# Second norms of an adaLN block: the feature sum by two accumulating matmuls, without GpSimd's addition of the two halves

### What is the reference?

```python
def _layernorm(x, axis=-1, eps=1e-05):
    m = jnp.mean(x, axis=axis, keepdims=True)
    v = jnp.var(x, axis=axis, keepdims=True)
    return (x - m) / jnp.sqrt(v + eps)
...
    h = _layernorm(x, axis=-1) * (1 + ca) + sa          # the first norm
    x = x + ga * _L0_attn_ref(h, ...)                   # 16 heads, rotary positions, causal
    h = _layernorm(x, axis=-1) * (1 + cb) + sb          # the second norm
    x = x + gb * _L0_ffn_ref(h, ...)
    return x
```

### Which lines change?

The rule for `direct` is widened from two norms to five: all second norms, and the first norm of batch 0. For the second norms of batches 0, 1 and 2 GpSimd returns at once from both sum steps (mean and variance), and TensorE takes the direct branch, with one matmul for each half and a wait for that half. The norms that still go through GpSimd are the first norms of batches 1, 2 and 3, and their wait counts them by `b`.

```diff
@@ class Norm
-                self.direct = self.L in (0, 2 * B - 1)
+                self.direct = b == 0 or shift == SB
@@ TensorE, norm_step
                 elif step < 2:
                     u, bank = uses.next()
                     pe.wait_ge(t_free, u - 1)
-                    pe.wait_ge((ln_summed, ln_varsum)[step], norm.L)
+                    pe.wait_ge((ln_summed, ln_varsum)[step], norm.b)
                     nc.tensor.matmul(bank[:, :], ones_d[:, :], norm.sum, start=True, stop=True).then_inc(t_full, 1)
```

### Where does the old version spend its time?

The page is one execution under the profiler, slowest core; times in us unless marked ns, Lnnn a source line. Parts: engine busy times, 40 slices in busy tenths (PEclk is TensorE's granted clock), DMA queues, the critical chain, the costliest instruction groups (busy, mean ns, idle before and its releaser), DMA issues.

```text
span 779.2 us, 14471 instructions
## 1 busy us (share of the span) xinstructions
PE 723.9 (93%) x4552; PEld 440.3 (57%) x4552; DVE 615.0 (79%) x1420; ACT 593.6 (76%) x1356; POOL 575.3 (74%) x457
## 2 busy tenths in 40 slices
PE   6879999999969999999999999999999999989865
PEld 4345566666536666566546666566546666646422
DVE  4589899999788999898648999898528999866345
ACT  4379899999738899797638899797619899766336
POOL 1699989998668789797567889797818889781204
PEclk8799999999999999999999999999999999999978
DMA  8342444333203222122113222122113222210000
GB/s 320 86 136 59 134 120 122 82 86 95 66 13 83 55 66 58 42 62 74 42 41 80 58 65 58 42 62 48 42 41 82 66 57 55 53 31 1 28 0 27
DMA packets 31866, 53.38 MB, mean 69 GB/s; under 512 B 5297, under 2 KB 8369, under 8 KB 31793
## 3 DMA queue, kind: packets, MB, share of 16 engines
q1 hardware_dynamic: 31792, 52.48, 25.7%
HBM read 16.81 MB, written 2.10 MB: 24 GB/s over the span
## 4 chain that ended last, share of the span: by engine, by line
PE 65%; DVE 13%; POOL 8%; issue 7%; ACT 5%; DMA 2%; POOLq 0%; DVEq 0%; SPq 0%; ACTq 0%
PE t_bank L1080 13%; PE q_bank L1080 13%; PE k_bank L1080 13%; PE ctx_bank L1080 9%; PE s_bank L1080 8%; PE t_bank L1140 6%; POOL rotated L514 3%; DVE pT_split L859 3%; DVE s_bank L866 2%; POOL rotated L517 2%; DMA x_in<-in_xT 2%; DVE turned L839 1%; DVE prob L851 1%; POOL q_split L534 1%; PE t_bank L1100 1%
## 5 line engine op out<-in xcount | busy, mean ns | idle before, releaser
L517 POOL TENSOR_TENSOR rotated<-rotated,turned 128x512 f32<-128x512 f32 x128 | 181.7, 1419 | 10.0
L514 POOL TENSOR_TENSOR rotated<-swapped,cos_sin 128x512 f32<-128x512 f32 x128 | 165.9, 1296 | 8.8 <-DMA swapped<-biased 8.5
L859 DVE SCALAR_TENSOR_TENSOR pT_split<-t_bank,pT_split 128x512 f16<-128x512 f32 (+1 forms) x192 | 109.5, 597 | 28.7 <-ACT pT_split L623 28.3
L643 ACT ACTIVATE s_bank<-s_bank,neg_max 128x512 f32<-128x512 f32 (+3 forms) x256 | 129.0, 507 | 3.7 <-DVE neg_max L866 3.7
L623 ACT ACTIVATE pT_split<-t_bank 128x512 f16<-128x512 f32 (+1 forms) x192 | 94.0, 523 | 41.1 <-PE t_bank L1140 38.8
L866 DVE CUSTOM_DVE_ANT_0 s_bank<-s_bank,mask 128x512 f32<-128x512 f32 (+3 forms) x256 | 120.2, 513 | 0.0
L534 POOL TENSOR_TENSOR k_split<-rotated,k_split 128x512 f16<-128x512 f32 x64 | 75.0, 1171 | 58.6 <-ACT k_split L637 57.8
L1080 PE MATMUL s_bank<-k_split,q_split 128*128 128x512 f16 (+3 forms) x768 | 114.8, 299 | 0.0
L1080 PE MATMUL ctx_bank<-pT_split,v_split 128*128 128x512 f16 (+3 forms) x768 | 114.8, 299 | 0.0
L1140 PE MATMUL t_bank<-ident,prob 128*128 128x128 f32 x640 | 93.2, 274 | 16.8 <-DVE prob L851 5.2
L1080 PE MATMUL q_bank<-h_split,w_split 128*128 128x512 f16 x384 | 96.3, 388 | 7.2 <-issue 5.2
(11 more groups left out here) (150 smaller groups left out, 1196.1 us busy)
## 6 DMA issues: line engine op xcount, KB each, us to landing
swapped<-biased SPq DMA_DIRECT2D x256, 128.0 KB, 2.3
residual<-in_wqkvT SPq DMA_DIRECT2D x9, 512.0 KB, 6.4
x_in<-in_xT SPq DMA_DIRECT2D x4, 512.0 KB, 4.4
scratch<-in_woT SPq DMA_DIRECT2D x4, 512.0 KB, 4.2
residual<-in_xT SPq DMA_DIRECT2D x4, 512.0 KB, 4.2
out_T<-residual SPq DMA_DIRECT2D x8, 256.0 KB, 2.4
arena<-in_wqkvT SPq DMA_DIRECT2D x3, 512.0 KB, 7.3
prob<-in_wmod SPq DMA_DIRECT2D x1, 1024.0 KB, 10.4
```

What stands on the lines that cost most here:

```text
L514: nc.gpsimd.tensor_tensor(rotated[:, i], swapped[:, i], cos_sin[:, 1], ALU.mult).then_inc(rope_sin, 1)
L517: nc.gpsimd.tensor_tensor(rotated[:, i], rotated[:, i], turned[:, i], ALU.add).then_inc(rope_done, 1)
L643: nc.scalar.activation(s_flat[:, o:o + w], s_flat[:, o:o + w], ACT.Exp, bias=neg_max[:, j % 2, qt:qt + 1], scale=-1.0, accum_out=row_sum[: ...
L859: nc.vector.scalar_tensor_tensor(out=lo, in0=bank[:, 0:t_width(use)], scalar=P_SCALE, in1=hi, op0=ALU.mult, op1=ALU.subtract).then_inc(t_f ...
```

### How fast was the old version?

| | us |
|---|---|
| Median of 3 runs | 783.79 |
| Lowest to highest | 782.53 to 784.60 |
| The profiled execution's own time | 781.01 |
| Its span | 779.2 |
| PE busy (share of the span) | 723.9 (93%) |
| DVE busy | 615.0 (79%) |
| ACT busy | 593.6 (76%) |
| POOL busy | 575.3 (74%) |
| Granted TensorE clock, mean | 0.975 of full speed |

### What was predicted before the run?

The prediction took TensorE to bound the kernel where the change acts: 783.8 us before, plus 5.2 for six added matmuls, less about 1.2 coming back, net 4.0, gives 787.8 us, range 785.0 to 790.5 us.

### Did it help?

Change in run time: +0.94%.

| | before | after |
|---|---|---|
| Median, us | 783.16 (6 runs) | 791.16 (6 runs) |
| Lowest to highest, us | 780.94 to 785.49 | 783.50 to 791.77 |
| The profiled execution's own time, us | 781.01 | 787.02 |
| Its span, us | 779.2 | 785.2 |

The ratio of after to before is 1.0094, with a 95% interval of 1.0051 to 1.0138: slower by 4.0 to 10.8 us, 8.0 by the medians. The median of before takes in three further runs beside those of the earlier table.

A forecast was written before the change was run, and what follows sets the result against it.

The forecast's parts named there:

- TensorE bounds the kernel at the second norms of batches 0, 1 and 2: In the batches' first quads the chain of waits runs between PE groups, with the ones matmul a link, 0.87 us each.
- each added matmul stands on the path: Six added fp32 matmuls, 5.2 to 6.4 us, nearly all on the path, delaying DVE's subtraction and the transposes behind the mean.
- TensorE did not wait for GpSimd's additions at these sums: Outside the chain near 586 us, TensorE doesn't wait for GpSimd's additions, 1.26 us each, so removing them frees no time there.
- the rival by which GpSimd's rotation sets the pace: Heads behind each norm: additions leave the path, 1.26 us in three batches, giving about 780.0 us; faster by over 0.3%: 0.05.
- The price of one added matmul: At the six sums: from 0.87 us in the chain to about 1.1 us, as two in a row took 2.13 us.
- what was said to come back: 1 to 1.5 us regained, about 1.2 us in the sum, from GpSimd's chain in the third stretch and heads behind norms.
- GpSimd's earlier start near 586 us: Third stretch: the addition is a chain link; without it the two rotation steps behind it start up to 1.26 us earlier.
- the full DVE: In the heads after each norm, DVE is nearly as full as PE and may take up a little of the delay.

### Why was the prediction wrong, point by point?

The forecast was 787.8 us, in a range of 785.0 to 790.5 us; the median was 791.16 us. The main cause of the slower time is six fp32 matmuls with the tile of ones that the change put on TensorE's chain: 5.2 us.

**That TensorE bounds the kernel at the second norms of batches 0, 1 and 2, and that each added matmul stands on the path, held.** The link of the chain grew from 0.87 to 1.73 us at each sum, and everything behind it came 0.86 us later; six of them make 5.2 us. With the additions kept and the matmul merely issued twice the kernel was 6.9 us slower, and issued three times 12.5 us slower, so the loss goes with the matmuls.

**That TensorE did not wait for GpSimd's additions at these sums held.** With the additions taken out and no matmul added (each sum then covers only half of the features), the kernel's time was that of before (ratio 1.0011, 0.9986 to 1.0035). The same run answers the rival by which GpSimd's rotation sets the pace and the changed kernel takes about 780.0 us: without the additions nothing got faster.

**The price of one added matmul, put at 0.87 to about 1.1 us, held at its lower end.** The 1.1 us was half of the 2.13 us that the timeline shows for a pair in the last norm. The timeline also counts the start of the first matmul under the work before it: between heads it shows 1.02 us for one matmul and 1.88 us for a pair, so the second costs 0.86 us.

**The step that failed is what was said to come back: 1 to 1.5 us, from GpSimd's earlier start near 586 us, behind the second norm of batch 2, and from heads in which DVE is nearly full.** Neither came back. The chain near 586 us had GpSimd's addition as a link, but with the additions gone and no matmul added, the two heads that follow came no earlier (0.00 us): a second chain, through TensorE, was just as long. And the full DVE, meant to absorb some of the delay, did the opposite in some executions. DVE's own steps of the norm met GpSimd's instructions at another moment and took 0.91 us longer in one batch of the profiled execution of the changed kernel (5.33 instead of 4.42 us for four steps), and the heads there lost 0.91 us. With the matmul issued twice this happened in all three batches, by 1.1, 1.2 and 0.9 us. The opposite was seen too, but small: in three other traces, a second one of the changed kernel among them, the heads behind the second norm of batch 2 came 0.3 us earlier. What did come back in the profiled execution, 1.5 us near 700 us, was a stretch at full clock where before had a granted clock of 0.89, which the prediction didn't name.

By the Trainium skill, "SBUF — State Buffer", section "Who interferes with whom", a VectorE instruction with two SBUF inputs contends with a GpSimd one that reads SBUF, and the one that comes second waits for the other. The trace agrees for the low part of the norm (two SBUF inputs): 0.75 us when it began first, and GpSimd's instruction then 1.74 instead of 1.16 us; 1.65 us when GpSimd's began first.

Without the 1.2 us said to come back, 783.8 plus 5.2 would have given 789.0 us, inside the range; the measured median lies 0.7 us above the range. The 2.2 us from 789.0 us to the median are a loss for which the prediction had no term, and what they are made of stays open: part may be these collisions, part the scatter of executions. The executions of the changed kernel spread over 783.5 to 792.6 us, and its two profiled ones took 787.02 and 785.86 us, 4.1 and 2.9 us less than the medians of their series, so no trace shows what the longer ones lost. The nearest is the longest execution with the matmul issued twice (790.83 us), which was profiled: beside the sums it lost 3.7 us in the heads with the three collisions and 1.0 us in a stretch at the lower clock. The 5.2 us lie inside the interval of the first measurement of the change (4.0 to 10.8 us) and just under that of the second (5.6 to 11.6 us). With DVE's norm steps made light in both kernels the change cost 4.6 us (about 1.5 to 7.7), which points to the collisions but doesn't prove their share.

### What carries over to other kernels?

Six additions on an engine that nobody waited for at these sums cost nothing here, and moving them to the engine that carries the chain cost their full time there: 0.86 us for every fp32 matmul of 128x512. Before counting a shortened link as gain, ask whether a second chain of nearly the same length runs beside it; to know, take the link out and leave the rest. When VectorE and GpSimd are both busy, shifting one engine by a microsecond can also change which of their instructions meet. Here such places lost 0.9 to 1.4 us each or nothing, and the largest gain was 0.3 us. And a trace is one execution: set its own time beside the median before reading the whole loss from it.

### What did the runs show of the hardware?

A DVE instruction over 128x512 with two SBUF inputs took 0.74 us by itself. Where a GpSimd tensor_tensor was running as it began, it took what was left of that one, by the profile's spans, plus about 0.55 us: 0.87 us with 0.32 us left, 1.34 with 0.79, 1.80 with 1.25. With under 0.2 us left it took the 0.74 us. A lighter DVE instruction with one SBUF tensor as input (tensor_scalar, 128x512, fp32 to fp16) took 0.47 us, and 1.47 us beside a GpSimd instruction in one place.

After a stop of TensorE of 5.20 us the granted clock of the same 7 us was 0.78, 0.54, 0.56 and 0.76 in four executions (of before, of the changed kernel, of the one with neither additions nor added matmuls, and of the changed kernel again). The two executions of the changed kernel lost 3.29 and 1.84 us between 227 and 248 us, so that two traces of one kernel may differ by about 1.5 us there.
